# Moving the row-maximum units and the turn ahead of prob times v in an attention loop

### What does this kernel compute?

```python
def reference(x, ctx_1024, g_xattn, g_ffn, L0_xattn_wq, L0_xattn_bq, ...):
    def _L0_xattn_ref(q, k, v, wq, bq, wk, bk, wv, bv, wo, bo):
        qh = _split_heads(q @ wq + bq)          # H = 16 heads of D_K = 16
        kh = _split_heads(k @ wk + bk)
        vh = _split_heads(v @ wv + bv)
        scores = jnp.einsum('bhsk,bhtk->bhst', qh, kh) / np.sqrt(D_K)
        attn = jax.nn.softmax(scores, axis=-1)
        wv_ = jnp.einsum('bhst,bhtk->bhsk', attn, vh)
        ...
        return cv @ wo + bo
    def _L0_ffn_ref(x, Wr, br, W1, b1, W2, b2):
        gates = entmax_bisect(xt @ Wr + br)     # 8 experts
        gates = jnp.where(gates > THRESH, gates, 0.0)
        h = jax.nn.relu(jnp.einsum('td,edf->etf', xt, W1) + b1[:, None, :])
        y = jnp.einsum('etf,efd->etd', h, W2) + b2[:, None, :]
        return jnp.einsum('etd,te->td', y, gates).reshape(B, S, D)
    # x: 4 x 512 x 256, ctx: 4 x 1601 x 256
    x = x + jnp.tanh(g_xattn[0]) * _L0_xattn_ref(_layernorm(x), ctx_1024, ctx_1024, ...)
    x = x + jnp.tanh(g_ffn[0]) * _L0_ffn_ref(_layernorm(x), ...)
    return x
```

### What does the change do?

In steps 0, 1, 4 and 5 the one item of the step (a unit, or in step 5 the turn) is made before `weigh_v` instead of after it. Step 2 had its item there already. Steps 3 and 6, with two units, keep one on each side. The sequence of items does not change, and neither does any other engine's program.

```diff
--- before.py
+++ after.py
@@ -225,7 +225,7 @@
 
         PRO = with_turn(0, units(0, 0, UNITS))
 
-        ITEM_PLAN = ((0, 1), (0, 1), (1, 0), (1, 1), (0, 1), (0, 1), (1, 1))
+        ITEM_PLAN = ((1, 0), (1, 0), (1, 0), (1, 1), (1, 0), (1, 0), (1, 1))
         FOLD_AT = (1, 3)
         QUARTER = S // GP
         GK = NG // KT
```

### Where does the old version spend its time?

How to read it: one execution, slowest core, us unless ns; L and a number is a source line. 1 busy time by engine, 2 the same in 40 slices (tenths; PEclk the granted TensorE clock), 3 DMA queues, 4 the chain that set the end, 5 groups by cost and what they waited for, 6 DMA issues and landing times.

```text
span 209.2 us, 4853 instructions; the slowest of 8 cores (208.2 to 209.3 us)
## 1 busy us (share of the span) xinstructions
PE 202.4 (97%) x1869; PEld 161.2 (77%) x1869; DVE 166.0 (79%) x332; ACT 147.0 (70%) x305; POOL 42.5 (20%) x66
## 2 busy tenths in 40 slices
PE   8899998999999999999999999999999999999994
PEld 8897886554455545444468999998999999999993
DVE  2596899789999899984956988886898788978552
ACT  2474425788878888798833988885888888888550
POOL 8126980002021643508002004100000000000000
PEclk9999999999999999999999999999999999999999
DMA  6973376679800002301400055555155555000001
GB/s 134 262 247 117 123 304 267 259 255 273 277 5 3 0 5 81 122 0 38 166 0 3 0 204 205 201 183 179 53 190 208 201 202 201 0 3 0 0 3 50
DMA packets 7079, 26.27 MB, mean 126 GB/s; under 512 B 1384, under 2 KB 3312, under 8 KB 5008
## 3 DMA queue, kind: packets, MB, share of 16 engines
q1 hardware_dynamic: 7056, 25.96, 36.7%
HBM read 19.98 MB, written 0.26 MB: 97 GB/s over the span
## 4 chain that ended last, share of the span: by engine, by line
PE 85%; ACT 5%; DVE 4%; DMA 3%; issue 1%; SPq 1%; DVEq 0%
PE psum L1342 22%; PE psum L1362 22%; PE psum L1248 13%; PE psum L1062 9%; PE psum L1124 8%; PE psum L1235 7%; ACT prob L618 3%; DMA wk_raw<-in_wk 3%; DVE mx L762 1%; PE psum L1139 1%; ACT o_sb L609 1%; PE psum L1192 1%; PE psum L1154 1%; DVE divided L825 1%; PE psum L1392 1%
## 5 line engine op out<-in xcount | busy, mean ns | idle before, releaser
L762 DVE TENSOR_REDUCE mx<-psum 128x2 f32<-128x800 f32 (+2 forms) x64 | 61.4, 989 | 6.8 <-PE psum L1124 6.5
L618 ACT ACTIVATE prob<-psum 128x512 f32<-128x512 f32 (+1 forms) x112 | 57.2, 567 | 13.0 <-PE psum L1235 10.6
L889 DVE TENSOR_TENSOR w_lo<-w_raw,w_hi 128x512 fp32r<-128x512 f32 x56 | 38.4, 686 | 12.1 <-ACT w_hi L603 12.0
L1362 PE MATMUL psum<-w_hi,h_hi 128*128 128x256 f32 x128 | 36.1, 282 | 0.0
L1362 PE MATMUL psum<-w_hi,h_lo 128*128 128x256 f32 x128 | 35.9, 281 | 0.0
L1362 PE MATMUL psum<-w_lo,h_hi 128*128 128x256 f32 x128 | 35.8, 280 | 0.0
L1248 PE MATMUL psum<-prob,v_sb 128*17 128x256 f32 (+1 forms) x416 | 35.1, 385 | 0.5
L603 ACT ACTIVATE w_hi<-w_raw 128x512 fp32r<-128x512 f32 x56 | 35.2, 629 | 0.0
L1342 PE MATMUL psum<-xT_hi,w_hi 128*128 128x256 f32 x128 | 33.2, 281 | 0.1
L660 ACT ACTIVATE r_sb<-psum,cols_c 128x256 f32<-128x256 f32 x64 | 30.2, 473 | 4.2 <-PE psum L1342 2.9
L1342 PE MATMUL psum<-xT_hi,w_lo 128*128 128x256 f32 x128 | 32.9, 280 | 0.0
(11 more groups left out here) (176 smaller groups left out, 276.8 us busy)
## 6 DMA issues: line engine op xcount, KB each, us to landing
w_raw<-in_W SPq DMA_DIRECT2D x16, 1024.0 KB, 5.9
k_st<-kp_hi SPq DMA_DIRECT2D x14, 200.2 KB, 2.3
k_st<-kp_lo SPq DMA_DIRECT2D x7, 200.2 KB, 2.3
ctx_raw<-in_ctxT SPq DMA_DIRECT2D x2, 400.0 KB, 8.5
q_st<-qp_hi SPq DMA_DIRECT2D x4, 128.0 KB, 2.3
ctx_raw<-in_ctxT SPq DMA_DIRECT2D x1, 402.0 KB, 5.7
ctx_raw<-in_ctxT SPq DMA_DIRECT2D x1, 399.0 KB, 10.0
k_st<-kp_hi SPq DMA_DIRECT2D x6, 50.0 KB, 1.9
```

Of the source, the lines that this page charges most:

```text
L618: eng.activation(prob[gs % PR][0:r, 0:len(tiles), h, :], score_bank(gs, h)[0:r, 0:S * len(tiles)] .rearrange("p (n s) -> p n s", s=S), ACT ...
L762: eng.tensor_reduce(mx2[:, g % 2, st, :, c], slot_of(item).rearrange("p (h t) -> p h t", h=HG)[:, :, 0:real_width(c)], AX.X, ALU.max).then ...
L889: eng.tensor_tensor(dst, raw, hi.bitcast(fp32), ALU.subtract).then_inc(S_("we_lo"), 1)
L1362: last = eng.matmul(expert_out(e, i), (h_hi, h_lo)[a][j % HR][:, 128 * i:128 * i + 128], w2[e % 2][c][:, f, :], start=(f == 0 and (i == 0 ...
```

### How fast was the old version?

| what | value |
|---|---|
| median of 3 runs | 211.32 us (211.2 to 212.8) |
| profiled execution's own time | 211.08 us |
| span of its slowest core | 209.3 us (cores 208.2 to 209.3) |
| PE busy | 202.4 us, 97% of the span |
| DVE busy | 166.0 us, 79% |
| ACT busy | 147.0 us, 70% |
| POOL busy | 42.5 us, 20% |
| granted TensorE clock | 1.0 on 7 cores, 0.998 on one |

### What happened to the run time?

The kernel now needs 0.77% more time.

The new order takes 213.23 us (median of 8 runs, 213.1 to 213.36) against 211.24 us before: a ratio of 1.0077, 95% interval 1.0058 to 1.0097, about 2.0 us by the medians. The slowest core's span went from 209.3 to 211.6 us. TensorE is still busy 97% of it, and the granted clock of the profiled executions is 0.998 to 1.0 on every core, before and after, so the clock plays no part.

What follows compares the result with a forecast made beforehand. The prediction took TensorE, busy 8.41 of 8.50 us in a group's stretch, as the engine that never stops. Stalls of 1.2 us, partly given back, left 211.3 + 0.8 = 212.1 us, range 210.6 to 214.2.

Steps and rivals of the forecast that it cites:

- By TensorE's own work the order is worth nothing: Attention stage, TensorE's order: a step takes 1.17 us in the new order against 1.18 us in the old.
- The turn comes sooner and gains nothing: Turn in step 5: comes about 0.55 us sooner, but its reader has units queued ahead, so no gain.
- Three units in a row stall on the two slots: Steps 3 into 4 and 6 into 0: the third unit waits until VectorE has read the first; 1.2 us in all.
- about 0.1 us each: Expected TensorE stall at each place with three units in a row, two places in each of six groups.
- The time after which a slot is free again: Score slots: at earliest 0.35 us of matmul plus 0.93, about 1.3 us; 1.5 to 1.6 where VectorE is behind.
- The time until TensorE wants the slot: Three units in a row: starts 0.83 and then 0.29 + 0.34 us apart, 1.46 us for three.
- Some is given back where TensorE waits for ScalarE anyway: TensorE's waits for ScalarE absorb part of the 1.2 us of stalls, leaving 0.8 us added.
- The strongest way to a slower kernel: VectorE, 0.56 us idle per stretch, never catches up: 0.3 us per tight place, 3.6 us in all, 214.9 us.

### Why the forecast's range held and its cost was less than half the measured one

**The main cause.** The new order makes three row-maximum units close behind each other twice in every group of heads, and the third must wait until VectorE has read the first out of one of the two PSUM slots. Each wait costs TensorE about 0.16 us, so a group's period went from 8.80 to 9.12 us, and six periods are 1.91 of the 2.0 us. With VectorE's reductions cut from 0.99 to 0.58 us each and all else left, old and new order have the same period, 8.80 us, and the same time within the noise (0.9974 and 0.9967 of the kernel before). Moving only the two units that make the rows of three costs everything (213.37 against 211.53 us); moving only the other unit and the turn costs nothing (211.46 against 211.53 us).

**"By TensorE's own work the order is worth nothing" was right for the period, not for the single step.** The forecast had read 1.17 against 1.18 us a step from starts in the profile and taken it for every step. With short reductions both orders have a period of 8.80 us, but it is made up differently: from the starts of the scores, steps 0, 2, 4 and 5 take 1.09, 1.32, 1.09 and 1.36 us in the new order and 1.17, 1.25, 1.17 and 1.27 in the old. Why these differences cancel is open, and the forecast had no reason for it, so the agreement of the sums was partly luck.

**"The turn comes sooner and gains nothing" was right.** Moved alone it gave 211.30 against 211.42 us, ratio 0.9991 (0.9980 to 1.0002).

**"Three units in a row stall on the two slots" was right, with both places named; "about 0.1 us each" was too small.** (One detail was not: the row from step 3 into step 4 is the last unit of one group and the first two of the next, and the row from step 6 into step 0 lies within one group.) Two terms were off, both to the same side.
- The time after which a slot is free again was put at 0.35 us of matmul plus 0.93 us of read, 1.28 us. In the trace after, the first unit starts at 61.98 and its read at 62.36 (0.38 us). A read takes 0.99 us (0.98 to 1.00 for all 64 of the kernel before); the 0.93 came from three reads in a row in 2.78 us, which overlap. The third unit's load starts at 63.41, 0.06 us behind that read's end: 1.43 us.
- The time until TensorE wants the slot was put at 1.46 us. This counted 0.34 us from the scores to the unit, which is what they take directly behind prob times v. With short reductions, so without a wait, the scores between two units take 0.24 us, and the unit's weight load begins 0.11 us sooner still: 1.24 us from the first unit's matmul (61.07) to the third's weight load (62.31).

So the wait is 1.43 less 1.24, 0.19 us, at each of the two places, of which about 0.16 us reach the period (0.32 us for two). By the forecast's own terms the slot was free 0.2 us before it was wanted. Its 0.1 us of stall was an allowance for VectorE being behind or for the small reduction that ends a group's units standing between, and neither happened: the sign and the place came from the right mechanism, but the stall itself from a reason that did not hold. That part of the forecast was luck. The trace of the kernel before had such a place, in step 2, where the scores stand between two units and no slot is waited for:

```profile
64.25 0.44 PE L1235 MATMUL psum<-q_st,k_st 64*128 64x256 f32 x4
64.42 0.19 PEld L1124 LDWEIGHTS psum<-k_st,q_st 64*128 64x128 f32 x2
...
64.53 0.34 PE L1124 MATMUL psum<-k_st,q_st 64*128 64x400 f32 x2
```

It is 0.28 us to the unit and 0.17 us to its load. With these the slot would have been wanted after 0.83 + 0.29 + 0.17 = 1.29 us (an estimate from rows of the kernel before), and the margin would have been nothing.

**"Some is given back where TensorE waits for ScalarE anyway" was wrong.** Of the 1.2 us expected at the twelve places (two in each of six groups), the forecast struck 0.4 us. Nothing was given back: with the full reductions the new order's steps 0 and 4 take 1.25 instead of 1.09 us, and its other five steps are as long as with the short ones, within 0.01 us. TensorE's wait for the copied outputs in step 2, where the give-back should have been, hangs on ScalarE's exponentials. Those of step 1 in turn waited 0.27 us for scores that TensorE had made late; in the kernel before, the exponentials of steps 0 and 1 together take 2.28 us, 0.1 us more than two pairs of 1.09.

**The strongest way to a slower kernel named the wrong condition.** It had VectorE never catching up, since it was busy 7.94 of 8.50 us (a stretch a little shorter than the group's 8.79). VectorE was not behind at these places: it had been idle 0.33 and 0.56 us just before it read the first of the three. The limit is the round trip of a slot, not VectorE's load.

**Why the wait costs more than the 0.08 us by which the unit is late.** With a free slot the third unit's weight load begins 0.13 us after its scores' start and runs under them. Held by the slot, the load begins together with the matmul, and prob times v follows after 0.37 instead of 0.28 us. That the lost cover of the load is the reason is a reading and not shown by itself: no run takes the cover away without the wait, and behind prob times v a unit's load and matmul also begin together (both at 61.90 with short reductions) while the scores follow after 0.28 us. The Trainium skill, page "TensorE: Matmul & The Clock Gate", section "The mechanism", says that a weight load is pulled ahead of matmuls in flight where its row group does not conflict with theirs or where it goes to the background weight buffer. Where no slot was waited for, the trace agrees that the load runs ahead: load at 62.31, matmul at 62.42, with the scores begun at 62.18. Which of the two conditions held, the trace does not show.

**What was misread on the way.** Compared step by step with the kernel before, the turn's step and the step with the output copy are 0.09 and 0.06 to 0.07 us longer as well, which looked like a cost of TensorE's own order and of later scores for ScalarE. Both are just as long with short reductions, and the period is still 8.80 us, because steps 0 and 4 are then 0.08 us shorter each than in the old order. Only whole periods compare orders; a step's length depends on its neighbours.

### What carries over to other kernels?

With two buffers between a producer and a consumer, look at every third item, not at the mean load. The distance from item n's start to the moment item n+2 is wanted must exceed the round trip of the buffer: produce, hand over, one whole read and hand back (here 1.43 us). A shorter distance stalls the producer even if the consumer is idle elsewhere. Count the wanted moment at the weight load, not at the matmul (here 0.11 us sooner), and take distances from a place with the same neighbours. Here making an item sooner gained nothing anywhere, and it cost time where it put three items close together, so a plan with single and double steps should keep its pairs apart from their neighbours.

### What did the runs show of the hardware that was not expected?

The time from one group of matmuls to the next depends on both neighbours. The scores (four matmuls, 64 rows, 256 columns) lead to the next group after 0.24 to 0.28 us between two units, 0.34 us between prob times v and a unit, and 0.43 us between prob times v and the turn or a second prob times v. Yet the sums over a period agree in both orders to 0.01 us when no slot is waited for. And a reduction of VectorE over 128x800 takes 0.99 us wherever it stands, but reads in a row overlap: three take 2.78 us and four 3.72 us, so one starts about 0.90 us after the other (with short reductions one takes 0.58 us and two 1.06). The mean of a row of reads, 0.93 us, therefore understates how long a slot is held.
